# Graph attention layers written out graph by graph, with the row choice moved ahead and the statistics one graph behind

### Which function is being tuned?

```
x: [4, 1024, 1024]   ctx: [4, 1024, 256]
# 1. two graph attention layers over ctx; the adjacency is layernorm(x), the mask is -1e10 * (1 - adj)
e = leaky_relu(attn_self[:, :, None] + attn_neigh[:, None, :]) + MASK_VAL * (1.0 - adj)
alpha = softmax(e);  out = elu(alpha @ feat + b)          # 8 heads of 128
x = x + layer1(layer0(ctx))
# 2. an FFN on the 128 rows of each graph with the highest logit
logits = layernorm(x) @ Wr + br;  weights, idx = top_k(logits, 128);  tokens = sort(idx)
out_l = gelu(fx @ W1 + b1) @ W2 + b2                      # 1024 -> 4096 -> 1024
x = layernorm(x); x = x + that
x[tokens] += softmax(weights) * out_l
```

### What does the change do?

The loop over the middle graphs is written out, and the order in every queue is another. Maxima are taken two graphs ahead, the count, places and list one ahead, in slots 0 and 1; count and list matmuls stand in the middle of a layer 1 slot; two chunks of layer 0 stand in each slot. Statistics are taken in two halves of a graph. A rank is one count of greater logits; the tie break goes, and a column of ones shows a tie to the flag. One-hot matrices are made in one operation. Maxima, places and the FFN's first bias are moved by rows and turned by a matmul. Layer 1's relu goes into VectorE's operation (max straight from PSUM).

```diff
-        for t in range(NT):
-            e.tensor_scalar(s.diag[:, t], k.slot[:], s.rank[:, t:t + 1], None,
-                            ALU.is_equal).then_inc(s.onehot_made, 1)
+        e.tensor_tensor(s.diag[:], k.slot[:].unsqueeze(1).to_broadcast([P, NT, P]),
+                        s.rank[:].unsqueeze(2).to_broadcast([P, NT, P]), ALU.is_equal).then_inc(s.onehot_made, 1)
...
+            s.v.inc(e.tensor_scalar(counted, spread_ps, own, 0.0, ALU.is_gt, ALU.add, accum_out=s.rank[:, t:t + 1]))
...
-            e.dma_start(b1[:], a.fb1.rearrange("(c p) -> p c", p=P)).then_inc(bias_in, 16)
+        e.dma_start(b1_rows[0:NF], a.fb1.rearrange("(c p) -> c p", p=P)).then_inc(bias_in, 16)
...
+    def xrow(b):
+        return w2[:, b] if b < B - 1 else rows[:, b]
...
+    def sp_down(e, p, j):
+        n, c = p * FG + j, chunk_of(p, j)
+        if isinstance(p, int) and p == 0:
+            e.wait_ge(tok_sum, min(j + 1, B - 1))
...
+            e.dma_start(argmax_dram[b].rearrange("(t p) o -> t (p o)", p=P), argmax_rows[:]).then_inc(argmax_out, 16)
...
             k.pool(e)
-
+            pool_twice(e, 0)
+            pool_rows(e, 0)
+            pool_twice(e, 1)
             for b in range(B):
-                pool_twice(e, b)
-                pool_rows(e, b)
                 if b:
                     x1(b - 1)
+                if b + 1 < B:
+                    pool_rows(e, b + 1)
+                if b + 2 < B:
+                    pool_twice(e, b + 2)
...
         @block.tensor
...
-                    pe_layer1(e, b, S)
-                    if S == ROWS_AT and not last:
-                        choose(b + 1)
+                def between(S):
+                    def at(e):
+                        if S == 0 and b + 1 < B:
+                            pe_count(e, b + 1)
+                        if S == 1 and b + 1 < B:
+                            pe_places(e, b + 1)
+                            pe_list(e, b + 1)
+                        if S == GS - 1 and b + 1 < B:
+                            pe_turn(e, b * NQ + 2)
+                        if S == 4 and b + 2 < B:
+                            pe_argmax(e, b + 2)
+                        if S == SLOTS - 1 and b + 1 < B:
+                            pe_turn(e, b * NQ + 3)
...
+                    if S == 1 and b + 1 < B:
+                        pe_place(e, b + 1)
+                    g, cs = chunks_of(b, S)
+                    for c in cs:
+                        pe_layer0(e, g, c)
+                    if S == 6 and b:
+                        s.pe_spread(e, b - 1)
+                    pe_layer1(e, b, S, between(S))
...
         @block.vector
...
+                    if b + 1 < B:
+                        if S == 0:
+                            dve_pairs(e, b + 1)
+                        if S == 1:
+                            dve_place(e, b + 1)
+                    if b + 2 < B and S < 4:
+                        dve_lead(e, b + 2, 2 * S)
...
+                        if 2 <= S < 6:
+                            s.dve_tile(e, before, 2 * S - 4)
+                            s.dve_tile(e, before, 2 * S - 3)
+                        if S == 3:
+                            s.dve_norm(e, before, 0)
+                        if S == 5:
+                            s.dve_norm(e, before, 1)
...
         @block.sync
...
+            e.wait_ge(l1_made, B * SLOTS)
+            f.sp_first(e)
+            sp_rows(e, B - 1, CT - 1)
```

More of the change, by code:

```diff
@@ L34 @@
 HALF = 512
-NV = 5
+NV = 7
 GROUP = 256
@@ L349, in make_ending, with make_ffn @@
     return s
-def make_ffn(nc, big, sem, k, s, a, out, rows_of, ps, rows):
+def make_ffn(nc, big, sem, k, s, a, out, rows_of, ps, rows, b1_rows):
     f = Names()
@@ L424, in sp_biases, with sp_up, sp_first @@
     def sp_biases(e):
-        with nc.allow_non_contiguous_dma(reason="the bias by partition, 16 KB"):
-            e.dma_start(b1[:], a.fb1.rearrange("(c p) -> p c", p=P)).then_inc(bias_in, 16)
+        e.dma_start(b1_rows[0:NF], a.fb1.rearrange("(c p) -> c p", p=P)).then_inc(bias_in, 16)
         e.dma_start(b2[:], a.fb2.rearrange("(a d) -> a d", a=1).to_broadcast([P, D])).then_inc(bias_in, 16)
-    def sp_weights(e, p):
-        first = isinstance(p, int) and p == 0
-        for j in range(FG):
[L432 to L441, removed]
+    def sp_up(e, p, j):
+        n, c = p * FG + j, chunk_of(p, j)
+        if not (isinstance(p, int) and p == 0):
+            e.wait_ge(w1_hi, n - FG + 1)
+            e.wait_ge(w1_lo, n - FG + 1)
+        e.dma_start(w1[:, j], w1_src[:, :, bass.ds(c * P, P)]).then_inc(w1_in[j], 16)
+    def sp_down(e, p, j):
+        n, c = p * FG + j, chunk_of(p, j)
+        if isinstance(p, int) and p == 0:
+            e.wait_ge(tok_sum, min(j + 1, B - 1))
+        else:
+            e.wait_ge(w2_hi, n - FG + 1)
+            e.wait_ge(w2_lo, n - FG + 1)
+        e.dma_start(w2[:, j], a.fw2[bass.ds(c * P, P), :]).then_inc(w2_in[j], 16)
+    def sp_first(e):
+        for j in range(FG):
+            sp_up(e, 0, j)
+            if j == 1:
                 sp_biases(e)
+    f.sp_first = sp_first
     def sp(e, beside=None):
         def turn(p):
-            sp_weights(e, p)
+            first = isinstance(p, int) and p == 0
+            for j in range(FG):
+                if not first:
+                    sp_up(e, p, j)
+                sp_down(e, p, j)
             if beside and isinstance(p, int):
@@ L456, in pool_tokens @@
         e.wait_ge(tok_made, b + 1)
-        if b >= 2:
-            e.wait_ge(tok_sum, b - 1)
-        e.indirect_dma_start(out=xrow[:, b % 2], out_offset=None, in_=a.x, element_offset=b * N * D,
+        if b == B - 1:
+            for h in range(2):
+                e.wait_ge(s.base_out[h], B * NT // 2 * 16)
+        e.indirect_dma_start(out=xrow(b), out_offset=None, in_=a.x, element_offset=b * N * D,
                              in_offset=bass.IndirectOffsetOnAxis(ap=s.token[:, b, 0:1], axis=0)
@@ L467, in pool @@
     def pool(e):
-        e.wait_ge(s.base_out, B * NT * 16)
+        for h in range(2):
+            e.wait_ge(s.base_out[h], B * NT // 2 * 16)
+        e.wait_ge(tok_sum, B)
         for b in range(B):
@@ L637, in act @@
     def act(e, free, beside=None):
-        e.wait_ge(bias_in, 32)
-        e.wait_ge(s.base_out, free * NT * 16)
+        e.wait_ge(b1_turned, 1)
+        e.activation(b1[:], ps[:, 4, 0:NF], ACT.Copy).then_inc(b1_made, 1)
+        e.wait_ge(b1_made, 1)
+        for h in range(2):
+            e.wait_ge(s.base_out[h], free * NT // 2 * 16)
         def turn(p):
@@ L730, in turn @@
                     beside(e, p, FG + r)
+        e.wait_ge(bias_in, 32)
+        e.matmul(ps[:, 4, 0:NF], b1_rows[0:NF], k.ident[0:NF, 0:NF], start=True, stop=True).then_inc(b1_turned, 1)
         e.wait_ge(fx_lo, 2 * (B - 1))
@@ L738, in build_lead @@
 def build_lead(nc, kept, a, out, rows_dram, argmax_dram, place_dram, flag):
[L743 to L755, removed]
+    BASE_AT = {4: range(0, NT // 2), 6: range(NT // 2, NT)}
+    SQUARE_AT = {3: 0, 4: 1, 5: 2, 6: 3}
+    Q_W0, Q_B0, Q_W1, Q_CTX, Q_A, Q_LEAD, Q_TIE = 0, 2, 3, 11, 12, 13, 14
+    NB = B * NT
     with ExitStack() as ctx:
@@ L902, in pe_layer0 @@
                 e.wait_ge(cx_lo, g + 1)
-            if not (isinstance(n, int) and n < 2):
+            if n >= 2:
                 e.wait_ge(l0_acts, 2 * (n - 1))
@@ L913, in act_layer0 @@
             e.wait_ge(l0_made, n + 1)
-            if not (isinstance(n, int) and n < 2):
+            if n >= 2:
                 e.wait_ge(h_sum, n - 1)
-            if not (isinstance(n, int) and n < 4):
+            if n >= 4:
                 e.wait_ge(h_lo, n - 3)
@@ L946, in pe_layer1 @@
                 e.wait_ge(h_lo, (g + 1) * KD)
-            if not (isinstance(n, int) and n < 2):
-                e.wait_ge(l1_acts, 2 * (n - 1))
+            if n >= 2:
+                e.wait_ge(y_made, n - 1)
             z = ps[:, 2 + h]
@@ L952, in pe_layer1 @@
             for kk in range(KD):
+                if kk == KD // 2 and between:
+                    between(e)
                 for i, (w, x) in enumerate(PARTS):
@@ new lines, in act_squares, with dve_argmax, pe_argmax @@
+            e.wait_ge(xa_read, n + 1)
+            e.activation(xa[:, t % 4], xa[:, t % 4], ACT.Square, accum_out=lead_sq[:, n:n + 1]).then_inc(xa_squared, 1)
+        def dve_argmax(e, b):
+            e.wait_ge(xa_read, b * NT + NT)
+            if b:
+                e.wait_ge(index_in, b * (NT * 16))
+            v.inc(e.tensor_copy(argmax[:], top_at[:, :, 0]))
+            e.tensor_copy(argmax_f[:], top_at[:, :, 0]).then_inc(argmax_made, 1)
+        def pe_argmax(e, b):
+            e.wait_ge(argmax_made, b + 1)
+            e.matmul(argmax_ps, argmax_f[:], k.ident[:], start=True, stop=True).then_inc(argmax_turned, 1)
@@ L1216, in _, with w1_chunk @@
         def _(e):
-            for n in range(4):
-                sp_lead(e, n, first=True, par=n)
+            def w1_chunk(c):
```

(226 more changed lines are left out.)

490 lines of the change are left out of this document (201 added, 289 removed).

### What did one profiled run look like?

The page is one execution under the profiler, slowest core; times in us unless marked ns, Lnnn a source line. Parts: engine busy times, 40 slices in busy tenths (PEclk is TensorE's granted clock), DMA queues, the critical chain, the costliest instruction groups (busy, mean ns, idle before and its releaser), DMA issues.

```text
span 1001.5 us, 10574 instructions
## 1 busy us (share of the span) xinstructions
PE 713.3 (71%) x3410; PEld 607.3 (61%) x3410; DVE 577.2 (58%) x1407; ACT 349.3 (35%) x597; POOL 148.8 (15%) x139
## 2 busy tenths in 40 slices
PE   0044964499147893448976359998999899999993
PEld 0043854487046672437765347987878687888892
DVE  8352947267484685747496339793444443535672
ACT  5113630355003652026325332552424040413460
POOL 0313011422313041140401600002000000000000
PEclk9999995699657797558997579999999899999997
DMA  8602750369421898035987993476314041514650
GB/s 252 147 6 100 271 44 0 54 186 210 36 18 36 326 319 121 0 53 199 275 265 266 274 269 123 156 244 232 117 52 147 22 147 32 157 43 147 194 164 25
DMA packets 106350, 143.41 MB, mean 143 GB/s; under 512 B 19987, under 2 KB 79411, under 8 KB 106293
## 3 DMA queue, kind: packets, MB, share of 16 engines
q1 hardware_dynamic: 96564, 115.44, 39.6%
q0 software_dynamic: 9728, 27.30, 11.6%
HBM read 115.42 MB, written 27.30 MB: 143 GB/s over the span
## 4 chain that ended last, share of the span: by engine, by line
PE 39%; issue 19%; DVE 14%; DMA 12%; POOL 8%; ACT 5%; SPq 1%; ACTq 0%; DVEq 0%; POOLq 0%
PE ps L703 16%; PE ps L685 16%; DMA fw<-in_L_ffn_W_dram 3%; POOL twice L1039 3%; ACT x L293 3%; POOL x L236 2%; DMA x<-in_x_dram 2%; DVE bn L248 2%; DMA cx<-in_ctx_dram,ctx_list 2%; DVE ps L251 2%; PE ps L954 2%; POOL cx L1120 1%; POOL next_index L1127 1%; DMA twice<-argmax 1%; DMA out_dram<-x 1%
## 5 line engine op out<-in xcount | busy, mean ns | idle before, releaser
L703 PE MATMUL ps<-fxT_hi,fw_hi 128*128 128x512 f32 (+2 forms) x352 | 123.3, 350 | 15.6 <-DVE fw_lo L539 15.6
L703 PE MATMUL ps<-fxT_lo,fw_hi 128*128 128x512 f32 (+2 forms) x352 | 122.6, 348 | 0.0
L703 PE MATMUL ps<-fxT_hi,fw_lo 128*128 128x512 f32 (+2 forms) x352 | 122.4, 348 | 0.0
L685 PE MATMUL ps<-fw_hi,hid_hi 128*128 128x512 f32 x256 | 104.6, 409 | 11.3 <-DVE fx L612 9.0
L685 PE MATMUL ps<-fw_hi,hid_lo 128*128 128x512 f32 x256 | 102.7, 401 | 0.0
L685 PE MATMUL ps<-fw_lo,hid_hi 128*128 128x512 f32 x256 | 102.6, 401 | 0.0
L954 PE MATMUL ps<-w_hi,hT_hi 128*128 128x512 f32 x256 | 101.9, 398 | 0.0
L954 PE MATMUL ps<-w_lo,hT_hi 128*128 128x512 f32 x256 | 101.5, 397 | 0.0
L954 PE MATMUL ps<-w_hi,hT_lo 128*128 128x512 f32 x256 | 101.4, 396 | 0.0
L1062 PE MATMUL ps<-upper,diag 128*128 128x8 f32 x64 | 14.3, 362 | 116.5 <-DVE upper L1056 116.5
L649 ACT ACTIVATE fw_hi<-fw 128x1024 fp32r<-128x1024 f32 x44 | 46.1, 1048 | 140.9 <-PE ps L685 140.9
(11 more groups left out here) (217 smaller groups left out, 1494.8 us busy)
## 6 DMA issues: line engine op xcount, KB each, us to landing
fw<-in_L_ffn_W_dram SPq DMA_DIRECT2D x88, 512.0 KB, 4.5
xa<-in_x_dram SPq DMA_DIRECT2D x32, 512.0 KB, 7.7
x<-in_x_dram SPq DMA_DIRECT2D x6, 2048.0 KB, 13.1
out_dram<-x SPq DMA_DIRECT2D x24, 512.0 KB, 4.1
layer_rows<-y SPq DMA_DIRECT2D x16, 512.0 KB, 8.4
x<-in_L_xattn_W_dram SPq DMA_DIRECT2D x8, 512.0 KB, 9.0
cs<-in_ctx_dram SPq DMA_DIRECT2D x16, 256.0 KB, 4.1
x_last<-in_x_dram SPq DMA_DIRECT2D x2, 2048.0 KB, 10.9
```

Source lines behind the costliest of these rows:

```text
L685: ins = e.matmul(ps[:, 2 + r % 2], hids[w][:, j, b * P:(b + 1) * P], w2s[x][:, j, h * HALF:(h + 1) * HALF], start=(j == 0 and n == 0), sto ...
L703: ins = e.matmul(ps[:, j % 2, at], w1s[w][:, j % 2, kk], fxT[x][:, kk, at], start=(kk == 0 and i == 0), stop=(kk == KD - 1 and i == 2))
```

### How fast was the old version?

| | us |
|---|---|
| median of 3 runs | 1007.48 (1000.34 to 1008.62) |
| the profiled execution: its time, its span | 1002.99, 1001.5 |
| TensorE busy | 713.3 (71% of the span) |
| VectorE busy | 577.2 (58%) |
| ScalarE busy | 349.3 (35%) |
| GpSimd busy | 148.8 (15%) |

### Faster or slower?

The edit saved 9.2% of the run time.

The kernel takes 911.78 us (median of 4 runs, 911.00 to 912.53), before 1007.0 us: a ratio of 0.908, 95% interval 0.905 to 0.911. The profiled execution has a span of 909.2 us, 92.3 us less than before.

What follows compares the result with a forecast made beforehand. With the list waits gone, VectorE's 88 us was taken as the floor of graph 1. The terms summed as 1007 - 113 - 8 - 30 = 856 us; the forecast was 853 us, range 815 to 895.

Steps and rivals of the forecast that it cites:

- The list waits, 113 us off the path: In the layers, maxima made two graphs ahead and the list one ahead should take 113 us of TensorE's waits off the path.
- The start, 8 us less: Before the layers, the scattered 9.8 us write of maxima becomes a write by rows, gaining about 8 us.
- New waits, charged with 20 us: In the layers, GpSimd's row adds ahead of context gathers, and the logits' spread behind the second statistics half: 20 us charged.
- VectorE's 88 us as the floor of graph 1: In graph 1, the change removes little VectorE work, so VectorE's 88 us becomes the graph's floor.
- A higher clock, worth 20 us over the graphs: Over the graphs, steadier TensorE work should raise the granted clock, 0.74 in the middle graph before, worth about 20 us.
- The entry of the FFN, 30 us less: At the FFN's entry, 50 us with a 27.3 us weight load, bias by rows and earlier tokens should give back about 30.
- The FFN passes as they were: In the FFN behind its entry, the passes were to stay as they are.
- The strongest way to a slower kernel: In three graphs, in-order queues lock; VectorE's 88.6 and TensorE's 82.4 add to 171 against 133 us: 1083 us; slower 0.03.

### Why was the prediction right in its direction and 59 us too low?

The main cause of the gain is that TensorE no longer waits for the lists of rows: those waits in the layers fell from 113.4 to 7.6 us. With the gather of the next graph's maxima put back behind the row adds of the graph behind, the wait ahead of the count grew by 57.9 us and the kernel by 58.8, to 970.57 us. Not all of it arrived, because VectorE and ScalarE keep their queues' order: work of the graph behind now stands in front of operations that TensorE waits for.

The forecast of 853 us had the layers 113 us shorter, the start 8, the entry of the FFN 30, and the FFN's passes as they were; its own sum of these is 856. Measured in the profiled executions, the layers gave 68.2, the start 8.8 and the entry 18.4, and the passes took 3.1 more. So 45 us of what is missing lie in the layers. There the list waits gave 105.8 and four smaller waits 14, and two waits that grew took 53 back. Against the forecast that is 33 more for new waits than the 20 charged, 20 for a clock that gave nothing, and 7 less from the lists, with the 14 on the other side.

- *The list waits, 113 us off the path.* Right: 105.8 us went.
- *The start, 8 us less.* Right: layer 0 begins at 79.9 instead of 88.7 us.
- *New waits, charged with 20 us.* This step failed, in size and for the most part in place. I had named two: GpSimd's row adds ahead of its gathers of context rows, and the spread of the logits behind the second half of the statistics. TensorE never waits for those gathers after. The spread's wait came, for the diagonal that it multiplies by: 30.2 us, 3.9 before. The larger one I had not named: the context rows are turned and split into a high half by ScalarE and a low half by VectorE, and the wait for the low half went from 6.1 to 37.9. That is 58 us in all, 53 of them behind the first matmul of layer 0. Two causes were shown. First, VectorE's queue: with the split of the turned rows moved ahead of the statistics in its slot the kernel took 900.71 us, and with the maxima of two graphs cut to 64 columns 895.43. Second, a small transfer: without the squares of the context rows, one of whose loads of 256 KB is issued behind 4 MB of x, it took 893.46. All three together gave 873.22 us.
- *VectorE's 88 us as the floor of graph 1.* It did not set the time: the graph took about 106 us with VectorE busy 81.4. With VectorE at 65.6 it still took 98.4, TensorE busy 79.7. What counts is which operation stands ahead of which, more than the sum of the work.
- *A higher clock, worth 20 us over the graphs.* Failed: TensorE was busy 304 us from layer 0 to the end of the layers, before and after. I had read the mean granted clock of 0.74 in the middle graph before as the clock of its matmuls. In fact an idle stretch of 11 us there had a granted clock of 0.50, the 1.2 GHz level, and a slot's 24 layer 1 matmuls soon behind it ran at 1.00, 2.4 GHz, in 5.46 us; a steady slot takes the same after. So the low mean was for a good part that of the idleness. The Trainium skill, "TensorE: Matmul & The Clock Gate", section "What's actually happening", has these two levels and the lower one for an idle array; the rows agree. After the change an idle stretch of 15.9 us lies between two slots, and the slot behind it ran at 0.84, its two halves of 12 matmuls in 3.83 and 2.94 us, against 2.74 in a steady one. The change also puts the count and list matmuls into the middle of layer 1 slots. Behind the 16 count matmuls of graph 2, of 8 columns each and with 1.1 us of idle ahead of them, a half slot ran at 0.50 throughout, in 5.32 us. Added up over the layers, the count and list matmuls' durations fell from 36.9 to 19.8 us, and those of the layer 1 products rose from 304.8 to 321.8 (matmuls overlap, so such sums are longer than the busy time): what the ones gained, the others lost. Two windows before, then two after (us from the span's start, length, busy times, granted clock, share of DMA, GB/s), and the half slot behind the count:

```profile
294.00:305.00 11.00, 0.00 (x0) 0.00 (x0) 4.95 (x31) 0.00 (x0) 6.72 (x8) 0.50 0.87 120
319.64:325.10 5.46, 5.46 (x25) 4.50 (x25) 5.46 (x18) 0.00 (x0) 0.00 (x0) 1.00 0.00 0
```

```profile
217.00:232.00 15.00, 0.00 (x0) 0.00 (x0) 14.38 (x40) 3.97 (x8) 2.71 (x3) 0.64 0.01 0
235.96:243.00 7.04, 7.04 (x28) 5.29 (x27) 6.55 (x15) 6.33 (x10) 0.00 (x0) 0.84 0.34 114
```

```profile
179.00 2.55 PE ps L1088 x16
181.55 5.32 PE ps L969 x12
```

- *The entry of the FFN, 30 us less.* Too large, and one reason was wrong. Up to the end of its first 24 matmuls the entry went from 50.1 to 31.7 us, 18.4 less. What went is the wait for weights: 15.4 us of it stood there before, 2.4 after, while the waits for the turned tokens stayed, 18.5 and 16.3. And 16 matmuls for the ranks, which stood there with their wait for some 4 us, now run inside the layers. With the bias by elements again the kernel took 912.14 us, no difference. By the traces, the first weights are now issued the moment the layers end and the weights of the second product wait for the tokens; before, the chain stood at a weight load of 27.3 us that was issued behind other loads, the biases among them. That order was not tried by itself.
- *The FFN passes as they were.* Nearly right: behind those 24 matmuls 413.5 us against 410.4. TensorE was busy 382.2 us there, 381.7 before, so nearly all of the 3 us is idle time. These are single traces, and whether it is more than their spread stays open.

The strongest way to a slower kernel, queues that lock so that VectorE's and TensorE's work add up, didn't come about: graph 1 took about 106 us, not 171. But its mechanism, order across in-order queues, is what took the larger part of the missing gain in the layers.

### What carries over to other kernels?

Here moving a chain a whole stage ahead took 106 us of waits off TensorE and gave the layers 68, since operations that TensorE waits for stood late in their own queues. For each wait that you mean to remove, walk the slot of every engine that feeds it, and ask what now stands ahead of the producer, including small side jobs whose input comes by DMA. A mean clock over a window with idle time says little on the matmuls in it: compare the same group of matmuls instead. And before you call one stage faster, check that both windows hold the same work: cut at 591.08 us before and at the first FFN matmul after, with 24 FFN matmuls on different sides, the FFN's entry would seem 25 us shorter instead of 18.4.

### What was not expected of the hardware?

A 256 KB load took 13.17 us from issue to landing behind two loads of 2 MB from the same issuing queue, 4.7 us in the median. The Trainium skill, "DMA: Bandwidth & Descriptors", section "Queues, rings and completion order", has each DMA engine take the descriptors of a ring in order; the 13.17 us agree. Sixteen matmuls with 8 columns each in the middle of a slot were followed by half a slot at 1.2 GHz, though TensorE had idled only 1.1 us: 5.32 us for 12 matmuls, against 2.74 at 2.4 GHz. And 16 KB of bias loaded by elements held the next issue of its queue for 12.18 us instead of 0.58, yet cost the kernel nothing that can be measured, 912.14 against 911.78 us; here the weights of the first two chunks were issued ahead of it.
